# Attention scores contracted over 64 partitions instead of 128: two heads side by side, without rows of zeros

## What was changed

`KS` is kept once. Each score and maximum matmul takes only the 64 partitions of its head from `QS` and `KS`: heads of even index 0 to 63, of odd index 64 to 127. The two fills with zeros on ScalarE, the constant that they read and their semaphores go. The fill with -MSCALE has the same size and lies in one piece per partition. Order, units, banks and all other waits stay.

```diff
-        KS = sb("KS", [P, H // 2, 2, S], F16)
+        KS = sb("KS", [P, H // 2, S], F16)
...
-                    sp.wait_ge(s_zpad, 2)
...
-                        to = QS[rows, 2 * g:2 * g + 2, :] if t == 0 else KS[rows, 2 * g:2 * g + 2, r, :]
+                        to = QS[rows, 2 * g:2 * g + 2, :] if t == 0 else KS[rows, 2 * g:2 * g + 2, :]
...
-            nc.gpsimd.memset(pad[:, :], 0.0).then_inc(s_pad, 1)
...
-                nc.gpsimd.memset(KS[64 * r + 32:64 * r + 64, :, r, :], -MSCALE).then_inc(s_kpad, 1)
+                nc.gpsimd.memset(KS[64 * r + 32:64 * r + 64, :, :], -MSCALE).then_inc(s_kpad, 1)
...
-            other_head_rows(0)
...
-                    other_head_rows(1)
...
-                    last = nc.tensor.matmul(dst, QS[:, pair, P * tt:P * (tt + 1)],
-                                            KS[:, pair, r, :], start=True, stop=True)
+                    head = slice(64 * r, 64 * (r + 1))
+                    last = nc.tensor.matmul(dst, QS[head, pair, P * tt:P * (tt + 1)],
+                                            KS[head, pair, :], start=True, stop=True)
...
-                    last = nc.tensor.matmul(SC[:, n % 2, r, :], KS[:, 2 * g + pp, r, P * st:P * (st + 1)],
-                                            QS[:, 2 * g + pp, :], start=True, stop=True)
+                    head = slice(64 * r, 64 * (r + 1))
+                    last = nc.tensor.matmul(SC[:, n % 2, r, :], KS[head, 2 * g + pp, P * st:P * (st + 1)],
+                                            QS[head, 2 * g + pp, :], start=True, stop=True)
```

More of the change, by code:

```diff
@@ L58, in program @@
         ident = sb("ident", [P, P], F32)
-        pad = sb("pad", [P, 1], F32)
         WE = sb("WE", [P, NE, 6, KD * HID], F16)
@@ L177, in program @@
         s_qpad = sem("query_rows_padded")
-        s_pad = sem("zero_made")
         s_kpad = sem("key_rows_padded")
-        s_zpad = sem("other_heads_rows_cleared")
         s_wh = sem("weight_high_parts_made")
```

## The program it belongs to

```python
x = x + tanh(g_xattn) * xattn(layernorm(x), ctx)     # 4 batches, 512 tokens each, width 256
x = x + tanh(g_ffn) * moe(layernorm(x))              # 8 experts, top 2

# inside xattn, 16 heads of 16 dimensions
q = einsum('btf,hfd->bhtd', x_to, Wq) + bq
k = einsum('bsf,hfd->bhsd', x_from, Wk) + bk
v = einsum('bsf,hfd->bhsd', x_from, Wv) + bv
scores = einsum('bhtd,bhsd->bhts', q, k) / sqrt(16)
attn = softmax(scores)
out = einsum('bhts,bhsd->bhtd', attn, v)
```

## The kernel as it stood

| | before |
|---|---|
| time, median of 3 runs | 621.37 us (620.3 to 622.07) |
| profiled execution, its time / its span | 622.59 us / 620.2 us |
| TensorE busy / mean granted clock | 478.2 us (77%) / 0.924 |
| VectorE busy | 425.5 us (69%) |
| ScalarE busy | 258.6 us (42%) |
| reductions of the maxima, L953, VectorE | x256, 159.5 us |
| exponentials, L651, ScalarE | x128, 125.4 us |
| `max` matmuls, L1102 | x256, 97.4 us |
| `scores` matmuls, L1158 | x256, 77.7 us |
| `weigh` matmuls, L1172 | x512, 70.3 us |
| zero fills of `KS` on ScalarE, L623 | 2.43 to 6.04 us and 11.44 to 15.04 us |
| fills of `KS` with -MSCALE on GpSimd, L464 | x2, 3.5 us each |

### Profiler output for the unedited kernel

The page is one execution under the profiler, slowest core; times in us unless marked ns, Lnnn a source line. Parts: engine busy times, 40 slices in busy tenths (PEclk is TensorE's granted clock), DMA queues, the critical chain, the costliest instruction groups (busy, mean ns, idle before and its releaser), DMA issues.

```text
span 620.2 us, 9607 instructions
## 1 busy us (share of the span) xinstructions
PE 478.2 (77%) x2858; PEld 231.5 (37%) x2859; DVE 425.5 (69%) x909; ACT 258.6 (42%) x306; POOL 234.4 (38%) x190
## 2 busy tenths in 40 slices
PE   0565798797986875888887784779849999999970
PEld 0221232222342221343323221346526666666650
DVE  5899789888888874777878872378715655655640
ACT  8200656696556755236555485033102222222210
POOL 6304323554333563000500135114735555555431
PEclk9965999999997996998999799789969999999995
DMA  8023322344123233003110210223153433333322
GB/s 278 10 51 106 109 59 85 114 129 126 53 82 117 96 37 96 11 18 93 27 27 0 69 35 2 53 68 52 19 44 53 60 60 52 58 59 59 51 25 25
DMA packets 34961, 39.81 MB, mean 64 GB/s; under 512 B 12624, under 2 KB 28560, under 8 KB 34928
## 3 DMA queue, kind: packets, MB, share of 16 engines
q0 software_dynamic: 12544, 24.95, 18.6%
q1 hardware_dynamic: 22384, 14.44, 8.8%
HBM read 23.25 MB, written 9.76 MB: 53 GB/s over the span
## 4 chain that ended last, share of the span: by engine, by line
PE 45%; DVE 34%; DMA 11%; issue 5%; POOL 2%; ACT 2%; SPq 1%; POOLq 0%; ACTq 0%; DVEq 0%
DVE mx L953 15%; PE PV L1172 6%; PE SC L1059 5%; PE SC L1060 5%; PE SC L1061 5%; DMA out<-E,filled 3%; PE WB L1059 3%; PE WB L1061 3%; PE SC L1158 3%; PE WB L1060 2%; DVE xn L745 2%; PE WB L1102 2%; PE WB L1227 2%; DMA E<-rows_by_token,filled 2%; DVE nat L938 2%
## 5 line engine op out<-in xcount | busy, mean ns | idle before, releaser
L953 DVE TENSOR_REDUCE mx<-WB 128x1 f32<-128x512 f32 x256 | 159.5, 683 | 13.6 <-PE WB L1102 13.5
L651 ACT ACTIVATE E<-SC 128x1024 f32<-128x1024 f32 x128 | 125.4, 1021 | 89.2 <-PE SC L1158 88.9
L1102 PE MATMUL WB<-KS,WE 128*128 128x512 f16 x256 | 97.4, 410 | 28.0 <-DVE mx L953 13.8
L499 POOL TENSOR_TENSOR WE<-stage,WE 128x1024 f16<-128x1024 f32 x24 | 51.2, 2132 | 136.3 <-ACT stage L616 91.6
L1158 PE MATMUL SC<-WE,KS 128*128 128x512 f16 x256 | 77.7, 391 | 12.1 <-ACT E L651 11.0
L563 POOL DMA_INDIRECT out<-E,filled x39 | 61.8, 1584 | 50.2 <-ACT E L679 40.8
L1008 DVE CAST nat<-WB 128x256 f16<-128x256 f32 x39 | 16.6, 424 | 79.9 <-PE WB L1206 79.9
L1172 PE MATMUL PV<-E,V 128*17 128x512 f32 x512 | 70.3, 623 | 0.6 <-ACT E L651 0.6
L555 POOL DMA_INDIRECT E<-rows_by_token,filled x39 | 38.8, 995 | 71.9 <-PE WB L1206 60.9
L1059 PE MATMUL SC<-WE,nat 128*128 x156 | 61.4, 394 | 5.5 <-DVE nat L1010 4.9
L672 ACT ACTIVATE E<-SC 128x512 f32<-128x512 f32 x39 | 23.3, 598 | 97.9 <-PE SC L1061 97.9
(11 more groups left out here) (175 smaller groups left out, 795.5 us busy)
## 6 DMA issues: line engine op xcount, KB each, us to landing
stage<-in_w POOLq DMA_DIRECT2D x16, 512.0 KB, 4.0
stage<-in_wo POOLq DMA_DIRECT2D x8, 512.0 KB, 4.2
KS<-nat SPq DMA_DIRECT2D x96, 32.0 KB, 2.1
WE<-nat SPq DMA_DIRECT2D x96, 32.0 KB, 2.0
c<-in_ctxT POOLq DMA_DIRECT2D x4, 512.0 KB, 4.4
out<-X SPq DMA_DIRECT2D x4, 512.0 KB, 3.0
rows_by_token<-xn SPq DMA_DIRECT2D x4, 512.0 KB, 3.0
X<-in_x SPq DMA_DIRECT2D x1, 1536.0 KB, 10.6
```

Of the source, the lines that this page charges most:

```text
L499: nc.gpsimd.tensor_tensor(WE[:, e, 2 * m + 1, :], part_stage(n), WE[:, e, 2 * m, :], ALU.subtract).then_inc(s_wsplit, 1)
L651: nc.scalar.activation(E[:, n % 4, :, :], SC[:, n % 2, :, :], ACT.Exp, scale=SCORE_SCALE).then_inc(s_exp, 1)
L953: last = nc.vector.reduce_max(mx[:, g % 2, tt, (j % 2) * 2 + j // 2:(j % 2) * 2 + j // 2 + 1], src, AX_X)
L1102: last = nc.tensor.matmul(dst, QS[:, pair, P * tt:P * (tt + 1)], KS[:, pair, r, :], start=True, stop=True)
```

## Timing with the edit

Change in run time: +1.9%.

The kernel became slower: 635.13 us median (630.34 to 639.59, 10 runs) against 623.45 us of the kernel before (620.13 to 628.31, 10 runs beside them), a ratio of 1.0187 with a 95% interval of 1.0141 to 1.0233. Ratios compare undisturbed executions alone, those within 1.5% of the fastest of their kernel, so that a ratio can differ from that of the medians. The traces are of single executions: that of after took 640.09 us (span 637.7 us), 5 us above the median, that of before 622.59 us (span 620.2 us), so the two traces stand 17.5 us apart and the medians 11.7 us. After's mean granted clock of TensorE is 0.873 in its trace and 0.868 to 0.891 in the timed executions; that of the kernel before, in its executions beside the experiments, is 0.915 to 0.930.

A forecast was written before the change was run, and what follows sets the result against it. Attention's bound was taken to alternate between VectorE's reductions and TensorE. About 38 slots at 0.25 us gave 9.5 us, less 2 for slots that ScalarE, a transfer or the ring of banks ends: 614 us, range 605 to 621.5.

The forecast's parts named there:

- The two heads of a pair run side by side: In attention, the two heads' matmuls use different array halves and banks: each score pair takes 0.22 instead of 0.43 us.
- 0.25 us gained per TensorE-bound slot: In attention slots of 2.82 us, TensorE's work falls by up to 0.64 us; reductions, 2.58 us, take over, leaving 0.25.
- In about 38 slots: `weigh` on the chain in about 38 attention slots: 38 x 0.25 = 9.5 us, less 2 for slots ending otherwise.
- The clock is the strongest way to a slower kernel: Rival, slower 0.14: at granted 0.50 attention slots need 3.7 us, not 2.82; twelve cost 10.5 us, near 624.5 us.
- The going of the zero fills gives nothing: At the start, the two 3.6 us zero fills on ScalarE are off the chain of waits; removing them gains nothing.

## Afterwards

### Why the prediction was wrong

**The main cause.** Score and maximum matmuls with 64 instead of 128 rows let TensorE's granted clock fall from 2.4 to 1.2 GHz again and again during attention: for 109 us instead of 39 us. In the traces of both kernels, which stand 17.5 us apart, the 20 of 64 attention slots that were newly at the lower level lost 21.4 us; the 36 that kept the full level in both gained 4.4 us. With nothing but the rows of the two matmuls changed, and the zero fills and the double copy of the keys kept, the kernel took 635.4 us, as against 635.13 us with the whole change and 623.45 us before.

**It is the rows, not the time that TensorE rests.** With every such matmul put on the same 64 rows (half of the heads' scores left out), nothing could run side by side and at the full clock the slots were as long as before the change (2.81 us); the kernel still took 661.3 us, with 174 us of attention at the lower clock. From 140 to 158 us of that run TensorE had no idle time, with these matmuls 0.43 us apart, and the clock stayed at 0.50 throughout. The kernel before, just as dense with 128-row matmuls for 3 us at 0.50, had 0.97 in the next 3 us. The Trainium skill, "TensorE: Matmul & The Clock Gate", section "What's actually happening", says that the gate follows how busy the PE has been recently. The trace agrees with it where 128-row work is concerned; by that section alone a fully busy engine should have left the lower level, and here the measurement decides. Rows that multiply zeros held the clock up: that is what the "wasted" half of the array did before. Whether the chip counts rows as such, the power that they draw, or goes by the tiling mode isn't shown; no run here parts them. Nor is it shown why the clock was low for 174 us there and for 109 us after the change, with the same number of 64-row matmuls; that pairs side by side have all 128 rows at work at once would fit.

**"The two heads of a pair run side by side": right.** A score pair took 0.22 instead of 0.43 us at the full clock. The Trainium skill, "TensorEngine Tiling (Array Packing)", section "Key Properties", says that different tiles can execute in parallel, and the trace agrees (starts 0.01 us apart).

**"0.25 us gained per TensorE-bound slot": right mechanism, and even more, 0.35 us (2.47 for 2.82).** The reductions did take over as the limit, as forecast, but without a gap between them four took 2.47 us from start to start, where the forecast had taken the 2.58 us from the first start to the last end in the kernel before. **"In about 38 slots": wrong.** That number was got by dividing `weigh`'s share of the chain of waits (37 us) by the length of one `weigh`. But `weigh` is also on the chain in longer slots, where VectorE or the projections set the length: slots of 6.45 and 5.46 us are as long to 0.01 us after as before when the clock is full. Only seven slots of 2.82 us were at the full clock in both kernels. The term came to 9.5 us, cut to 7.5 for a forecast of 614; the 36 slots at the full clock in both gave 4.4 us together, which by itself would have led to 617 us.

**"The clock is the strongest way to a slower kernel", with a chance of 0.14: the step that failed.** The sum that gave 614 us has no term for the clock: its fall was put at nothing there and left to a rival, the 0.14 being the chance of any slower outcome. The rival's trigger was taken to be less time of work per slot, in stretches paced by VectorE; that a matmul on half the rows counts for less was not thought of. So it was read from one stretch of 10 us and given to twelve slots at 0.9 us each, 10.5 us, near 624.5 us in all; measured were 20 slots at 1.07 us each. So the price of a slot was about right; the clock's absence from the sum, the small weight of the rival and its count of slots were what failed. With the maximum matmuls alone on 64 rows, where the gain of pairs is eaten by steps between 64 and 128 rows, the kernel took 633.6 us; with the score matmuls alone, 627.2 us.

**"The going of the zero fills gives nothing": right.** The first `weigh` starts at 67.6 us after the change, 66.9 us before it, and at 67.5 us in the run that kept the fills.

### What to carry to other kernels

Before halving the rows of matmuls in a kernel whose TensorE waits for another engine now and then, look at the granted clock: rows that multiply zeros cost no time of their own, and here they kept the clock at 2.4 GHz. Packing shortened only the slots whose length TensorE set, by 0.35 us each in the seven of 2.82 us; where these are few, all that can be won is small beside a `weigh` that takes 1.84 instead of 0.98 us at the lower clock. And the number of steps that gain is read from the length of each step against its neighbours' limits, not by dividing an engine's share of the chain by the length of its instruction.

### What the runs showed of the hardware

- A fully busy TensorE can stay at 1.2 GHz: 18 us (140 to 158 us) without idle time at a granted 0.50, in the run with all score and maximum matmuls on the same 64 rows, 0.43 us apart, and `weigh` on 128 rows and 17 columns.
- A step from 128-row to 64-row matmuls or back took 0.1 us more from start to start (0.32 instead of 0.22 us), four times per slot in the runs that changed one kind only. The Trainium skill, "TensorEngine Tiling (Array Packing)", section "Key Properties", says that a change of the tiling mode drains the engine; the trace agrees and gives it this size.
- Side by side needs no neighbouring instruction of the same kind: a maximum matmul on one half and a score matmul on the other start 0.01 us apart (132.78 and 132.79 us after the change).
